# One transposing DMA for both heads in place of two, in a differential attention and mixture-of-experts kernel

## What was changed

Both heads' P is transposed by one DMA, of 12 blocks, once both low halves are written, and both heads' output by one DMA of 16 blocks. The two semaphores of each pair become one, and every waiter on one head's transpose waits for the joint one.

```diff
--- before.py
+++ after.py
@@ -295,7 +295,7 @@
         s_pcomb = sem("s_pcomb")
         s_phi = sem("s_phi")
         s_plo = sem("s_plo")
-        s_pT_in = [sem(f"s_pT_in{h}") for h in range(2)]
+        s_pT_in = sem("s_pT_in")
         s_pv = sem("s_pv")
         s_sumsq = sem("s_sumsq")
         s_meansq = sem("s_meansq")
@@ -303,7 +303,7 @@
         s_ocoef = sem("s_ocoef")
         s_onorm = sem("s_onorm")
         s_olo = sem("s_olo")
-        s_oT_in = [sem(f"s_oT_in{h}") for h in range(2)]
+        s_oT_in = sem("s_oT_in")
         s_heads_out = sem("s_heads_out")
         s_so_ready = sem("s_so_ready")
         s_s_out = sem("s_s_out")
@@ -444,24 +444,22 @@
                 n = b * NG + g
                 if not has(n, 1):
                     return
-                for h in range(2):
-                    if pos(n - 1):
-                        eng.wait_ge(s_pv, n * 2 + (h - 3))
-                        eng.sem_inc(s_load_turn, 1)
-                    eng.wait_ge(s_plo, n * 2 + (h - 1))
-                    transpose(ppT[:, h, :, :], pp[:, h, :], s_pT_in[h])
+                if pos(n - 1):
+                    eng.wait_ge(s_pv, n * 2 - 2)
+                    eng.sem_inc(s_load_turn, 1)
+                eng.wait_ge(s_plo, n * 2)
+                transpose(ppT[:, :, :, :].rearrange("p h c t -> p (h c) t"), pp[:, :, :].rearrange("p h n -> p (h n)"), s_pT_in)
 
             def transpose_o(b, g):
 
                 n = b * NG + g
                 if not has(n, 2):
                     return
-                for h in range(2):
-                    if pos(n - 2):
-                        eng.wait_ge(s_heads_out, n * 2 + (h - 5))
-                        eng.sem_inc(s_load_turn, 1)
-                    eng.wait_ge(s_olo, n * 2 + (h - 3))
-                    transpose(onT[:, h, :, :], on[:, h, :], s_oT_in[h])
+                if pos(n - 2):
+                    eng.wait_ge(s_heads_out, n * 2 - 4)
+                    eng.sem_inc(s_load_turn, 1)
+                eng.wait_ge(s_olo, n * 2 - 2)
+                transpose(onT[:, :, :, :].rearrange("p h c t -> p (h c) t"), on[:, :, :].rearrange("p h n -> p (h n)"), s_oT_in)
 
             def beside(b, g, x):
 
@@ -814,7 +812,7 @@
                 n, up = b * NG + g, (g + 1) % 2
                 if not has(n, 1):
                     return
-                eng.wait_ge(s_pT_in[h], n * 16)
+                eng.wait_ge(s_pT_in, n * 16)
                 if h == 0:
                     eng.wait_ge(s_vlo_ready, n)
                 if pos(n - 1):
@@ -831,7 +829,7 @@
                 n, hd = b * NG + g, 2 * ((g + NG - 2) % NG) + h
                 if not has(n, 2):
                     return
-                eng.wait_ge(s_oT_in[h], n * 16 - 16)
+                eng.wait_ge(s_oT_in, n * 16 - 16)
                 if isinstance(n, int) and n < 2 + NG:
                     eng.wait_ge(s_wohi, n - 1)
                     eng.wait_ge(s_wolo, n - 1)
@@ -1040,7 +1038,7 @@
                     return
                 eng.wait_ge(s_pcomb, n * 2 + (h - 1))
                 if pos(n - 1):
-                    eng.wait_ge(s_pT_in[h], n * 16 - 16)
+                    eng.wait_ge(s_pT_in, n * 16 - 16)
                 act(pp[:, h, 0:3 * P], ee[:, h, 0, :], ACT.Copy).then_inc(s_phi, 1)
 
             def squares(b, g, h):
@@ -1068,7 +1066,7 @@
                     return
                 eng.wait_ge(s_ocoef, n - 1)
                 if pos(n - 2):
-                    eng.wait_ge(s_oT_in[h], n * 16 - 32)
+                    eng.wait_ge(s_oT_in, n * 16 - 32)
                 for q in range(2):
                     l = act(on[:, h, q * VD:q * VD + VD], bPV[h][:, q * VD:q * VD + VD], ACT.Copy, scale=rc[:, par, 2 * h + q:2 * h + q + 1])
                 l.then_inc(s_onorm, 1)
```

## What the kernel has to compute

```python
def reference(...):
    # x: (8, 256, 256) fp32; 8 batches of 256 rows
    xn = _layernorm(x, axis=-1)
    # attention, H = 16, KV = 8, D = 128: 8 pairs of heads, a pair shares K and V with one other
    qkv = xn @ Wqkv_w.T + Wqkv_b
    q, k, v = jnp.split(qkv, [H * D, H * D + KV * D], axis=-1)
    ...
    p1 = attn_map(q[:, :, :, 0], k[:, :, :, 0])   # causal softmax(q k^T / sqrt(D))
    p2 = attn_map(q[:, :, :, 1], k[:, :, :, 1])
    p = p1 - lam * p2
    o = jnp.einsum('bhqk,bkhe->bqhe', p, v)       # 256 wide
    rms = jax.lax.rsqrt(jnp.mean(o * o, axis=-1, keepdims=True) + EPS)
    o = o * rms * subln_w * (1.0 - LAMBDA_INIT)
    s = o.reshape(B, S, H * D) @ out_w.T + out_b
    # 8 experts of width 704, the best 2 of each row, weighted by softmax
    g = silu(sum over experts of routes[:, e] * ((silu(xn @ w_gate.T) * (xn @ w_up.T)) @ w_out.T) + bias)
    return x + s * g
```

## Where the time went without the edit

| | before |
|---|---|
| median of 3 runs | 770.84 us (769.66 to 770.96) |
| the profiled execution | 768.54 us, its span 766.8 us |
| TensorE matmul busy, share of the span | 636.8 us, 83% |
| VectorE busy | 514.7 us, 67% |
| ScalarE busy | 457.1 us, 60% |
| transposes of WK tiles on the SyncE queue | 206, median 3.1 us to landing |

### Profiler output for the unedited kernel

The page is one execution under the profiler, slowest core; times in us unless marked ns, Lnnn a source line. Parts: engine busy times, 40 slices in busy tenths (PEclk is TensorE's granted clock), DMA queues, the critical chain, the costliest instruction groups (busy, mean ns, idle before and its releaser), DMA issues.

```text
span 766.8 us, 17577 instructions
## 1 busy us (share of the span) xinstructions
PE 636.8 (83%) x5397; PEld 498.8 (65%) x5398; DVE 514.7 (67%) x1188; ACT 457.1 (60%) x1347; POOL 180.2 (23%) x177
## 2 busy tenths in 40 slices
PE   0767878889889999989999998468999999999910
PEld 0645767778778888878888886334666666666510
DVE  3478967879878989879888888347443434344426
ACT  2578777568679898888898998235222222323201
POOL 1011211127882212111112111230212111111114
PEclk9989999999999999999999999788999999999965
DMA  9615466646695653834746546877756555555484
GB/s 313 209 21 117 130 114 122 123 107 142 154 227 111 121 129 73 167 73 87 162 88 118 131 97 135 257 168 205 122 116 127 109 120 109 121 107 121 98 300 164
DMA packets 239311, 105.76 MB, mean 138 GB/s; under 512 B 222144, under 2 KB 228544, under 8 KB 238976
## 3 DMA queue, kind: packets, MB, share of 16 engines
q1 hardware_dynamic: 232272, 83.74, 50.8%
q0 software_dynamic: 3744, 10.27, 4.3%
q10 hardware_dynamic: 3216, 10.77, 4.0%
HBM read 35.71 MB, written 14.46 MB: 65 GB/s over the span
## 4 chain that ended last, share of the span: by engine, by line
PE 40%; issue 17%; DVE 11%; DMA 10%; POOL 9%; ACT 9%; SPq 2%; ACTq 0%; POOLq 0%; DVEq 0%
PE PS L722 13%; PE PS L723 13%; PE PS L724 13%; DMA WK<-WK 7%; POOL xrow_dram L625 4%; POOL rm L672 2%; POOL WK L651 2%; DVE mx L1412 1%; DVE WK L1283 1%; ACT WK L1006 1%; DVE WK L1430 1%; ACT WK L1059 1%; ACT WK L1073 1%; DMA XTB<-GU 1%; ACT WK L1032 1%
## 5 line engine op out<-in xcount | busy, mean ns | idle before, releaser
L722 PE MATMUL PS<-WK 128*128 128x128 f16 (+1 forms) x448 | 118.4, 264 | 40.3 <-DMA WK<-WK 20.1
L722 PE MATMUL PS<-W,WK 128*128 128x256 f16 (+1 forms) x451 | 124.7, 277 | 15.7 <-DMA WK<-WK 15.7
L722 PE MATMUL PS<-XTB,W 128*128 128x256 f16 x384 | 107.4, 280 | 23.5 <-DMA XTB<-GU 21.0
L723 PE MATMUL PS<-W,WK 128*128 128x256 f16 (+1 forms) x451 | 124.7, 276 | 0.0
L724 PE MATMUL PS<-W,WK 128*128 128x256 f16 (+1 forms) x451 | 124.5, 276 | 0.0
L724 PE MATMUL PS<-WK 128*128 128x128 f16 (+1 forms) x448 | 118.6, 265 | 0.0
L723 PE MATMUL PS<-WK 128*128 128x128 f16 (+1 forms) x448 | 118.5, 265 | 0.0
L1006 ACT ACTIVATE WK<-PS,qkb 128x256 f16<-128x256 f32 x192 | 81.2, 486 | 51.8 <-PE PS L724 51.3
L723 PE MATMUL PS<-XTB,W 128*128 128x256 f16 x384 | 107.2, 279 | 0.0
L724 PE MATMUL PS<-XTB,W 128*128 128x256 f16 x384 | 106.9, 279 | 0.0
L1032 ACT ACTIVATE WK<-PS,ngm 128x128 f32<-128x128 f32 (+1 forms) x256 | 103.6, 446 | 2.2 <-DVE ngm L1416 2.2
(11 more groups left out here) (190 smaller groups left out, 1505.9 us busy)
## 6 DMA issues: line engine op xcount, KB each, us to landing
stage<-in_wgu SPq DMA_DIRECT2D x16, 704.0 KB, 5.0
GU<-y_dram SPq DMA_DIRECT2D x8, 512.0 KB, 7.1
WK<-WK SPq DMA_TRANSPOSE x206, 3.1
GU<-in_wqkv ACTq DMA_DIRECT2D x3, 1024.0 KB, 12.2
stage<-in_wd ACTq DMA_DIRECT2D x4, 768.0 KB, 4.7
W<-in_wd ACTq DMA_DIRECT2D x4, 768.0 KB, 7.3
s_dram<-WK SPq DMA_DIRECT2D x8, 256.0 KB, 3.8
WK<-s_dram SPq DMA_DIRECT2D x1, 2048.0 KB, 7.8
```

What stands on the lines that cost most here:

```text
L722: nc.tensor.matmul(o, ah, bh, start=first, stop=False, **kw)
L723: nc.tensor.matmul(o, al_, bh, start=False, stop=False, **kw)
```

## Forecast, written ahead of the run

The prediction took the attention loop through head 1's output transpose to bound the kernel. To 771 us it added 40 us for 18 steps and 17 us for about 12 earlier ones, 57 us in all: 828 us, range 792 to 865.

## Measured

The edit cost 8.1% of the run time.

The changed kernel took 834.78 us (median of 5 runs, 828.29 to 837.28) against 770.84 us before (5 runs too, 767.92 to 771.29): a ratio of 1.0814, 95% interval 1.0786 to 1.0842, or 64 us more. The profiled execution took 828.29 us, its span 826.5 us.

The account below looks back on a forecast made before the run.

Parts of the forecast that it names:

- the loop through head 1's output transpose: Attention stage: scores, maxima, head 1's low half, transposing DMA, head 1's projection, next scores; lengthened 2.6 us a step where binding.
- the larger DMA costs 1.3 us more: Merged output transpose: 16 blocks in place of 8 land about 1.3 us later, estimated from bytes moving at full rate.
- The other reading of the same rows: Transpose landings: six blocks in 2.7 us and eight in 3.3 us give a slope of 0.3 us a block.
- the loop had almost no slack in every step: Attention loop: head 1's DMA takes 4.76 to 4.87 us; TensorE waits in 10 of about 18 steps, 4.7 us in all.
- the flat 2.2 us for each of 18 late steps: Binding loop steps: 2.6 us more less some 0.4 us of hidden TensorE waits, 40 us over 18 steps.
- about 12 earlier steps lose 1.4 us each, 17 us: Steps before the 18, where other waits give more slack: 1.4 us each, 17 us in all.
- a later P is hidden: Head 0's P lands about 1 to 1.8 us later, but TensorE waits next for an eviction anyway.
- the shorter queue brings nothing: Transpose queue: about 1.2 us of issue less per pair, off the path, since head 1's output DMA waits for data.
- The strongest way to a faster kernel: Merged transpose lands no later than head 1's; shorter queue and hidden evictions pay 1.3 us: about 765 us; faster 7%.

## Looking back

### Why the direction and the size were right, and the split of the cost was not

The main cause of the 64 us is the merged transpose of the normalised output: one DMA of 16 blocks, which both heads' projections wait for. It stands in a loop that sets the length of a step: scores, maxima, the low half of head 1's output, its transpose, the output projection, the next scores. With the output merged and P left in two DMAs the kernel took 826.2 us against 770.1. Three things make that up.

- Head 0's projection, 12 matmuls, moves behind the landing of head 1's data. With this alone, and separate DMAs, the kernel took 790.3 us, 20 us more.
- One DMA of 16 blocks lands in 4.3 us where head 1's 8 blocks alone land in 3.1 us, and nothing of the output can be projected meanwhile. With the two DMAs kept apart but both issued late, the kernel took 797.2 us; with the one DMA, 826.2.
- In eight of the loop's 16 steps a fetch of 16 KB of TensorE's instructions starts before the transpose's last packets do, and the transpose lands after 5.5 to 6.0 us in place of 4.3. TensorE then waits 2.3 to 2.9 us, and in all eight the granted clock is down from 1.00 to 0.50 behind the wait, and the projection takes about 4.2 us and not 2.5. Over the whole kernel TensorE was busy 20.8 us longer with the same matmuls, about a third of the 59.7 us by which the profiled span grew. With a projection piece computed twice in the time of that wait, the changed kernel got 17.6 us faster, 817.2 us.

In the step at 311 us the last two of the merged DMA's 2080 packets start 4.9 us after the issue, behind a fetch of about 1 us, and the DMA lands in 6.0 us, where the one at 376 us, without a fetch, lands in 4.2 us. The wait before the projection is 2.8 us in the one, with a granted clock of 0.50 behind it, and 1.1 us in the other, with 1.00.

Point by point:

- That the kernel is held by the loop through head 1's output transpose, and that the change lengthens it: right. TensorE's wait for DMAs before the output projection grew from 12.0 to 60.7 us, and the measured 834.8 us stands beside a forecast of 828 us, range 792 to 865. That the two are so near is in part luck, as the next points show.
- That the larger DMA costs 1.3 us more, estimated from the rate of the bytes: right, 4.3 less 3.1 is 1.2 us. The DMA view has 2080 packets of 0.52 MB for 16 blocks, at 199 to 227 GB/s in nearly all slices of the transfer (376 to 381 us); eight blocks more, 0.26 MB, are 1.2 to 1.3 us at that rate. The other reading of the same rows, 0.3 us a block, would have made it 2.4 us and was wrong.
- That the loop had almost no slack in every step: wrong. The prediction took the 4.8 us of head 1's transpose, in the rows that it read, for its plain length. In those steps two or more of its last packets started only after an instruction fetch, 3.6 us or more after the issue; with all started after 2.6 us it takes 3.1 us, and such steps, 12.4 us long, had slack, as the run in which head 0 waits for both showed no wait there. The prediction also read that TensorE already waited for this transpose in 10 of about 18 steps, 4.7 us in all. Three of the ten waits, 1.5 us, stand before P times V; seven, 3.1 us, stand before the output projection, six of them behind landings of 4.7 to 4.9 us.
- So the flat 2.2 us for each of 18 late steps was wrong for both kinds: undisturbed steps became 13.5 to 14.1 us from 12.3 to 13, disturbed ones 16.4 to 17.9 us from about 13. Over the 16 steps of the loop the first matmuls of the projections span 246 us after and 205 us before, 41 us more or 2.6 us a step on average. The forecast had neither the late landing behind a fetch nor the fall of the clock; that it gave undisturbed steps no slack missed the other way, and these misses partly cancelled, at 40 us forecast for 18 steps.
- That about 12 earlier steps lose 1.4 us each, 17 us: wrong in place and size. The ten steps ahead of the loop lost 8 us (167 for 159). Another 10 us came in the five steps behind it (74 for 64).
- That a later P is hidden: nearly so in the changed kernel, where TensorE waits 20.5 us for DMAs before the scores and P times V, for 20.1 before; wrong taken alone. With only P merged this wait is 40.1 us and the kernel took 787.8 us, 17.7 us more, because P is issued after head 1's low half and lands in 3.7 us for 2.7. On top of the merged output it adds 834.8 - 826.2, 8.6 us, from kernels timed on different occasions.
- That the shorter queue brings nothing: right, since each output transpose waits for its data; and the issue of the merged one took mostly 1.7 to 2.0 us on the queue where one of two took 1.23 us, so the saving per pair is below the 1.2 us that was taken.

The strongest way to a faster kernel, that the merged DMA lands no later than head 1's did, half came true: in short steps it landed in 4.3 us, below the 4.8 us of the rows. It did not help, since the 4.8 us were those of disturbed steps, and disturbed the merged one takes 5.5 to 6.0 us. How the 36 us between 826.2 and 790.3 us part between the landing and the clock is known only in part: in the profiled executions, whose spans differ by 41.9 us, TensorE was busy 659.0 and 641.4 us with the same matmuls, so that 17.6 us are longer matmuls and the rest is idle time. What the slower matmuls cost beyond their own time stays open, as no run here held the clock up without also moving the fetches.

### What to carry to other kernels

Two transfers that feed two pieces of work in a row are a pipeline: joining them saves an issue on the queue (here two of 1.23 us became one of mostly 1.7 to 2.0 us), and pays with the first piece of work moved behind the whole transfer, which cost 20 us here, where the loop runs through it. Before a duration in the chain of waits is taken as a transfer's length, look for the same transfer in the trace's other steps, and at when its last packets start where it lands late. And price a growing wait of TensorE twice, for the wait and for the clock behind it: here waits of 1.1 to 1.9 us left the granted clock at 1.00 in the loop, after one of 2.0 us, with the two output transposes issued late, it was 0.50, and so it was after most waits of 2.3 to 2.9 us.

### What the runs showed of the hardware

- The changed kernel's page has 41 instruction packets of 16 KB on q8. In the loop they were 94 to 136 matmuls apart, and the one in the step at 311 us took 0.96 us of one DMA engine's time. Transposes whose last packets started only after such a fetch had begun landed after 5.5 to 6.0 us with 16 blocks, where it was 4.3 us without one, and after 4.7 to 4.9 us with 8 blocks, where it was 3.1 us. Eleven transposes of 8 blocks beside which a fetch started after 2.4 to 2.8 us, and whose last packets had started by 2.6 us, landed after 3.0 to 3.1 us all the same. Forty idle instructions in TensorE's program moved the fetches to other steps, and the long landings with them.
- Without a late fetch, a transpose from issue to landing took 2.7 us for 6 blocks of 128x128 in fp16, 3.1 for 8, 3.7 for 12 and 4.3 for 16: about 0.15 us for each further block.
- Useless matmuls in a wait can pay: 12 more a step made the changed kernel 17.6 us faster.
- Forty semaphore increments on TensorE's queue, placed ahead of a wait, held the next matmuls back until 3.8 us after the landing that they wait for.
